# A cross-attention and two-expert FFN kernel: the attention loop as straight code, and the value products of a step behind its four score pairs

**Profiler page.** The page is one execution under the profiler, slowest core; times in us unless marked ns, Lnnn a source line. Parts: engine busy times, 40 slices in busy tenths (PEclk is TensorE's granted clock), DMA queues, the critical chain, the costliest instruction groups (busy, mean ns, idle before and its releaser), DMA issues.

```text
span 1808.9 us, 35067 instructions
## 1 busy us (share of the span) xinstructions
PE 1645.1 (91%) x8920; PEld 1011.4 (56%) x8921; DVE 1110.8 (61%) x2276; ACT 990.8 (55%) x1906; POOL 406.9 (22%) x751
## 2 busy tenths in 40 slices
PE   4999989898989898999848999999998999999997
PEld 2333334333333333433316888888887888888885
DVE  6899978797979797999613343434443444334332
ACT  1788868686878686888743333333333333333332
POOL 3254434343434343443320000000000000000000
PEclk9999999898989999999978999999999999999999
DMA  3454553444535354455447111111116412212121
GB/s 135 137 174 146 173 167 124 160 146 144 180 121 171 116 185 126 161 187 181 148 160 302 48 45 37 47 35 47 38 44 239 164 53 70 66 50 70 52 70 35
DMA packets 153236, 214.83 MB, mean 119 GB/s; under 512 B 10496, under 2 KB 80128, under 8 KB 150592
## 3 DMA queue, kind: packets, MB, share of 16 engines
q1 hardware_dynamic: 147872, 196.78, 34.0%
q0 software_dynamic: 5280, 17.11, 2.4%
HBM read 102.11 MB, written 59.57 MB: 89 GB/s over the span
## 4 chain that ended last, share of the span: by engine, by line
PE 83%; ACT 6%; issue 6%; DVE 3%; DMA 1%; POOL 0%; SPq 0%; ACTq 0%; DVEq 0%; POOLq 0%
PE v_bank L879 21%; PE o_bank L928 20%; PE o_bank L786 13%; PE a_bank L772 13%; PE a_bank L746 6%; PE v_bank L759 4%; PE v_bank L746 3%; DVE maxes L978 2%; ACT probs L620 2%; ACT o_sb L687 2%; PE v_bank L823 1%; ACT qparts L663 1%; DMA x_res<-in_x 1%; PE v_bank L828 0%; DVE stats L984 0%
## 5 line engine op out<-in xcount | busy, mean ns | idle before, releaser
L978 DVE TENSOR_REDUCE maxes<-v_bank 128x1 f32<-128x512 f32 x1024 | 648.9, 680 | 92.5 <-PE v_bank L759 65.9
L620 ACT ACTIVATE probs<-a_bank 128x512 f32<-128x512 f32 x1024 | 550.6, 607 | 177.4 <-PE a_bank L772 174.4
L759 PE MATMUL v_bank<-kst,qst 64*128 64x512 f32 x1024 | 419.1, 486 | 37.9 <-DVE maxes L978 19.4
L928 PE MATMUL o_bank<-down_sb,act_t 128*128 x1584 | 412.0, 402 | 2.1 <-issue 2.1
L772 PE MATMUL a_bank<-qst,kst 64*128 64x512 f32 x1024 | 404.5, 467 | 9.6 <-ACT probs L620 9.4
L879 PE MATMUL v_bank<-up_sb,f_lnt 128*128 x1584 | 402.1, 403 | 4.0 <-issue 2.1
L772 PEld LDWEIGHTS a_bank<-qst,kst 64*128 64x128 f32 x1024 | 171.9, 188 | 313.6 <-ACT probs L620 228.7
L879 PEld LDWEIGHTS v_bank<-up_sb,f_lnt 128*128 128x128 f32 x1584 | 294.2, 190 | 74.7 <-issue 9.2
L786 PE MATMUL o_bank<-probs,vt 128*32 128x512 f32 x2048 | 280.1, 619 | 47.6 <-ACT o_sb L687 46.9
L928 PEld LDWEIGHTS o_bank<-down_sb,act_t 128*128 128x128 f32 x1584 | 288.1, 188 | 62.8 <-issue 3.0
L1111 DVE TENSOR_TENSOR leaky<-v_bank,half_h 128x512 f32<-128x512 f32 x132 | 91.4, 692 | 253.4 <-ACT half_h L720 253.4
(11 more groups left out here) (94 smaller groups left out, 1220.8 us busy)
## 6 DMA issues: line engine op xcount, KB each, us to landing
kst<-kparts SPq DMA_DIRECT2D x96, 256.0 KB, 4.2
qst<-qparts SPq DMA_DIRECT2D x96, 256.0 KB
rows_in<-sorted_rows SPq DMA_DIRECT2D x66, 258.0 KB, 2.8
up_t<-w_parts SPq DMA_DIRECT2D x32, 512.0 KB, 3.5
down_t<-w_parts SPq DMA_DIRECT2D x32, 512.0 KB
down_sb<-down_t SPq DMA_DIRECT2D x8, 2048.0 KB, 12.9
partial<-y_out SPq DMA_DIRECT2D x33, 256.0 KB, 2.9
part_in<-partial SPq DMA_DIRECT2D x33, 256.0 KB, 3.3
```

What stands on the lines that cost most here:

```text
L620: nc.scalar.activation(probs[:, q % 4, j, :], a_slot(it, s, j)[0][:, :], ACT.Exp, scale=SCALE).then_inc(a_read, 1)
L759: nc.tensor.matmul(bank[:, :], qst[top:top + HALF, slot, hp, c * P:(c + 1) * P], kst[top:top + HALF, slot, hp, :], start=True, stop=True). ...
L928: last = nc.tensor.matmul(y_bank[:, :], act_t[:, a, k, :], down_sb[:, place, w, k, :], start=(k == 0 and (a, w) == PRODUCTS[0]), stop=(k = ...
L978: nc.vector.reduce_max(maxes[:, score_slot(r, s), n:n + 1], v_slot(it, s, j)[0][:, :], AX.X).then_inc(v_read, 1)
```

**Old kernel.**

| what | value |
|---|---|
| time, median of 3 (lowest to highest) | 1810.39 us (1808.01 to 1811.67) |
| the profiled execution's time | 1810.63 us |
| its span | 1808.9 us |
| mean granted TensorE clock | 0.972 |
| busy over the span: PE, DVE, ACT, POOL | 91%, 61%, 55%, 22% |
| 60 to 850 us, the attention stage: PE, DVE, ACT busy | 706.9, 689.4, 630.1 of 790 us |

**Task.**

```python
def xattn(q, k, v):                       # q = layernorm(x), k = v = ctx
    qh = q.reshape(b * h, d // h, m)      # h = 8, d = 128, m = 512
    kh = k.reshape(b * h, d // h, -1)
    vh = v.reshape(b * h, c // h, -1)
    qk = einsum('bdm,bdn->bmn', qh, kh) * scale
    return einsum('bmn,bcn->bcm', softmax(qk), vh).reshape(b, c, m)

x = x + xattn(layernorm(x), ctx, ctx)
h = einsum('nd,ehd->enh', layernorm(x), w_fc)
a = square(where(h >= 0, h, 0.5 * h))
x = x + (top-1 expert's  a @ w_proj.T, times its router weight)
```

**Change tried.** The loop of `iterations` is dropped: all steps from -3 to 32 are emitted one after the other, with constants for semaphore values. The calls of `settled`, a `sem_inc` on a semaphore that nobody waits for, are dropped from the attention stage on SyncE, GpSimd and VectorE. On TensorE the product of a substep is issued after its four pairs and after the transposes for ScalarE, ahead of those for VectorE.

```diff
-        def iterations(eng, emit):
-
-            first = RING + 2
-            end = first + (NB - 4 - first) // RING * RING
-            for it in range(-3, first):
-                emit(it, it % RING)
-            with eng.Fori(first, end, RING) as n:
-                for k in range(RING):
-                    emit(n + k, (first + k) % RING)
-            for it in range(end, NB + 1):
+        def iterations(emit):
+
+            for it in range(-3, NB + 1):
                 emit(it, it % RING)
...
                 wait(sp, q_done, b)
-                settled(sp)
                 sp.dma_start(x_in[:, :], x_eh[b]).then_inc(x_loaded, 16)
...
             def step(it, r):
                 for s in range(NQ):
                     for j in range(NCH):
-                        if j == 2 and has(it):
-                            product(it, s)
                         if a_exists(it, s, j):
                             shift(it, r, s, j)
                         if v_exists(it, s, j):
                             score(it, r, s, j)
                     more_for_scalar(it, s)
+                    if has(it):
+                        product(it, s)
                     more_for_vector(it, r, s)
 
-            iterations(pe, step)
+            iterations(step)
```

More of the change, by code:

```diff
@@ L408, in store_weights @@
                     sp.dma_start(wst[w][:, :], block_of(it + 1)).then_inc(wst_loaded[w], 16)
-            iterations(sp, step)
+            iterations(step)
             def load_down(p, e):
@@ L503, in power @@
                 pool.wait_ge(have, b + 1)
-                settled(pool)
                 pool.tensor_scalar(tmp[:, :], var, EPS, None, ALU.add).then_inc(mid, 1)
@@ L590, in step @@
                         in_=row[:, last, :], in_offset=None).then_inc(scattered, 16)
-            iterations(pool, step)
+            iterations(step)
             pool.wait_ge(pad_done, 1)
@@ L687, in o_evac @@
                 nc.scalar.activation(o_sb[:, g, :], o_bank[:, :], ACT.Copy).then_inc(o_moved[g], 1)
-            iterations(sc, step)
+            iterations(step)
             nc.scalar.activation(left_mark[:, :], neghalf[:, :], ACT.Copy).then_inc(scalar_left, 1)
@@ L989, in input_moments @@
                     wait(dve, bias1_done, b)
-                    settled(dve)
                     nc.vector.bn_aggr(mv1[:, :], stats1[:, :]).then_inc(mv1_done, 1)
@@ L1064, in shifts @@
                                                op1=ALU.subtract).then_inc(v_read, 1)
-            iterations(dve, step)
+            iterations(step)
             dve.wait_ge(pad_a, 1)
```

**Forecast.** The prediction took VectorE to bound the attention stage, with TensorE close behind. From 1810.4 us it subtracted 53 us for the loop's turns and 4 us for moving the product, giving 1753 us, range 1736 to 1774.

**Effect.** The edit saved 3.3% of the run time.

The changed kernel took 1751.05 us (median; 1750.42 to 1751.83) against 1811.03 us for the kernel before in the same comparison. The ratio is 0.967, with a 95% interval from 0.9653 to 0.9687: faster by 60 us.

The account below looks back on a forecast made before the run.

Parts of the forecast that it names:

- VectorE sets the pace in the attention stage: Attention stage: VectorE bounds it with TensorE close behind; its 32 maxima per step cost 20.4 us.
- The six double pauses: VectorE's loop in the attention stage: idle ahead of a maximum, then ahead of the moments, at six turns, 41.0 us in all.
- Straight code brings 53 us: Attention stage: dropping the loop of seven rounds removes its six turns, a gain taken as 53 us.
- 52 us by turns: Attention loop: six turns at some 8.6 us each, from gaps between TensorE's products, give 52 us.
- 59 us by steps: Attention loop: 28.3 us a step against 25.3 us in the straight steps, over 19.8 steps, gives 59 us.
- The price of 8.6 us a turn: Attention loop: each turn costs a 9.96 us product gap and a late neighbour, less usual distances, some 8.6 us.
- TensorE's waits for `o_sb` go: TensorE, attention stage: with the product behind the fourth pair, 44.7 us of waits mostly go; little reaches the end.
- The move gains 4 us: TensorE, attention stage: placing the product behind the fourth pair was counted as a gain of 4 us.
- The way to a slower end: Attention substeps: VectorE and ScalarE run dry 0.25 us in each of 256, 64 us, giving 1822 us; chance of slower 0.04.

**Why the prediction was right, and where it missed.**

The main cause of the 60 us is VectorE's loop in the attention stage. At each of its six turns VectorE stood still for 3.8 to 4.1 us and, a few instructions later, for 2.4 to 3.1 us, 41.0 us in all. Four score banks can't cover that: TensorE waited 31.3 us for them over the six turns, and came back at about half its clock (0.51 over ten microseconds behind one of them).
Point by point:

- *VectorE sets the pace in the attention stage.* Right. Freeing the other four engines of their loops changed nothing, freeing VectorE gave 50.8 us.
- *The six double pauses are the turns of the loop, and straight steps have none.* Right. They came every 85.8 us, one round of three steps, and are gone in straight code.
- *Straight code brings 53 us* (between 52 us by turns and 59 us by steps). Straight code without the move measured 57.1 us (1810.2 to 1753.1 us). The price of 8.6 us a turn was right for VectorE: its straight code alone gave 50.8 us, 8.5 us a turn. The estimate by turns missed another 6 us, which come once VectorE no longer pauses (1759.4 against 1753.1 us). They belong to the other engines' loops or to the dropped `settled` calls, or to both; the two weren't told apart. The 53 us leaned on the lower of its two estimates, and the higher one, 59 us by steps, was the nearer.
- *TensorE's waits for `o_sb` go, but little of it reaches the end, as VectorE is nearly full.* Right in both. With straight code they fall from 49.7 us to nothing when the product moves, and TensorE's waits for `probs` grow from 6.6 to 57.5 us. The same 705 maxima pass in 560 us either way. A wait changed its name; the pace didn't change.
- *The move gains 4 us.* This term was mis-sized, and isn't shown to be a gain at all. On top of straight code the medians differ by 2.1 us, in two comparisons whose intervals overlap (ratios 0.967 and 0.9683). With the loop kept, the move alone made the kernel slower, 1820.5 us against 1810.2 us, since each turn became about 1.5 us dearer. The prediction added the two parts as if they were independent; they aren't. The move costs 10 us beside a loop that pauses, and shows neither a cost nor a gain clear of noise beside straight code.
- *The way to a slower end, a long stretch without a pair that starves ScalarE and VectorE by 0.25 us in each substep.* It didn't come. From 192 to 752 us VectorE was busy for 524.5 us with the move on top of straight code, and for 525.8 us without it.

The sum, 1753 us, lay 2 us from the 1751.05 us measured, with straight code 4 us too small and the move 2 us too large. That two misses nearly cancel is luck.

The Trainium skill, "Runtime: NRT & Kernel Launch", section "Instruction fetch mechanics", says that a taken branch to a target outside the two pages held makes the engine wait until the page is fetched. The traces agree: four packets of some 8 KB around a turn of VectorE (two around each pause of the one from 430 to 441 us). It also says that TensorE holds four times as much code as most engines. That agrees with TensorE's turns, which didn't pause with three steps in the body, and paused for 7.4 and 8.5 us with six, when the other instruction queue moved 62 packets of some 16 KB in place of 30, four around each pause.

**What to carry to other kernels.**

Look for idle time put down to "issue" that comes back with the period of a loop: it is the loop's turn, and it costs more than the pause where the buffers around it are shallow and TensorE's clock falls. The cure is straight code on the engine that pauses, or a body short enough to stay loaded; the other engines' loops may stay for little (here they and the `settled` calls together were worth 6 of 57 us). A wait that vanishes on an engine that isn't the bottleneck is no gain: count what passes in a fixed stretch.

**What the runs showed of the hardware.**

- A turn's price depends on the engine and the length of the body: on VectorE 6.2 to 7.1 us of pauses with three steps in it (5.8 to 8.1 us over all kernels with this body), no pause with one; on TensorE none with three steps, 7.4 and 8.5 us with six.
- The second pause of VectorE's turn comes 1.9 us of work behind the first (three instructions, from 435.13 to 437.01 us). What sets the 3 to 4 us of one is open. In the first pause, from 431 to 435 us, the data queue kept the DMA engines 81.5% busy; in the second, from 437 to 440 us, only 37.0%, and it still lasted 3.05 us. So busy DMA engines aren't needed for such a pause; whether they lengthen it wasn't tried.
- Code comes in packets whose times show whether a body is loaded again: at a turn of three steps on VectorE four packets in 11 us, with one step in its body none in 465 us; the queue read as TensorE's none in 525 us with three steps, four around each turn with six.
- Two changes that look independent were not: moving the product cost 10 us with the loop, and nothing measurable without it.
